# Decoder layer on eight cores: bias reads of slots 4 to 31 issued by ScalarE in its own transfer queue

## The chip, the cores and the metric

The kernel runs on the 8 cores of one Trainium2 chip. Each core computes 8 of the 64 sequences with all weights; no core talks to another. Every engine of a core (TensorE "PE", VectorE "DVE", ScalarE "ACT", GpSimd "POOL", SyncE "SP") has its own program, runs it in order, and is held by semaphores. The metric is the device time of the slowest core in microseconds.

## What is computed

One post-norm decoder layer in float32 on 64 sequences of 128 tokens with 256 features: self-attention with a learned relative bias, cross-attention with 16 heads, and a mixture of 8 experts of which 2 are taken, each followed by a residual sum and a layer norm. Only the relative bias matters for the change:

```python
R = (X @ Wr + br).reshape(b, t, h, nb).transpose(0, 2, 1, 3)
d = jnp.arange(t)[:, None] - jnp.arange(t)[None, :]
D_ntT = jnp.where(valid[None, :, :], b_nd[:, jnp.clip(d, 0, maxlen - 1)], 0.0)
extra = jnp.einsum('bhtn,ntp->bhtp', R, D_ntT)
logits = jnp.einsum('bhtd,bhpd->bhtp', Q, K) / math.sqrt(dq) + bias + extra
```

## The kernel before

A core handles its 8 sequences as 4 groups of two. Attention is cut into 64 **slots** of four heads (two heads times two sequences for self-attention, kind "A"; kind "B" is cross-attention). The slots run in the order A of group 0 (slots 0 to 7), A of group 1 (8 to 15), B of group 0 (16 to 23), A of group 2 (24 to 31), B of group 1, A of group 3 (40 to 47), B of group 2, B of group 3. The A slots alone, counted through, have the **bias numbers** 0 to 31, written 8g + m for slot m of group g; bias numbers 16 to 23 are slots 24 to 31, and 24 to 31 are slots 40 to 47.

The program is a hand-written table of steps (`STEPS`, lines 52 to 148) from -7 to 68. In step t every engine runs its own share: PE computes the scores of slots t + 1 and t + 2 (every other step, L797) and transposes the probabilities of slot t (`turn`, L812); DVE adds the bias to the scores of slot t + 1 (`mask`, L1260; the tile `low` is its row minimum), copies the transposed probabilities of slot t (L1280) and inverts the sums of slot t + 1 (`inv`, L1269); ACT takes the exponentials of slot t + 1 (`exps`, L947); POOL scales them (`normalise`, L1368). Round this the table places the projections (items such as Q/3@1: third piece of Q of group 1), whose PSUM results ACT copies out (L891 Q, L902 K, L907 V, L914 R, L923, L964).

The bias of a slot is a matrix whose rows are shifted against each other. PE multiplies (L693), DVE writes the product into one of two tiles `c_s` (item C, L1077), SP writes that to HBM with a padded row (`bias_write`, item BW, L511, tile `bias_scratch`) and reads it back with a row one element shorter, which shifts it (`bias_read`, item BR, L500), into one of three tiles `bias`. The read waits until its own write has landed (`bias_w[m]`) and until the mask three bias numbers earlier is done (`masked["A"]`), since it overwrites that tile. The mask waits for the read (`bias_r[m]`). Item C of a later slot waits for the write of the slot two before (`bias_w`), which frees its `c_s`.

SP issues every transfer of the kernel, in the order of the table: weights (item TW, L478), inputs (TX, L493; LDX, L554), constants (TC: L523 the projection bias, L530 the projection weights `wp_s`), bias writes and reads, and the outputs (ST, L558). A wait of one holds up all that follow. ACT issues none.

Of the kernel before, what the change touches and what calls it, by code (L numbers as in the profile page):

```python
# [169 lines left out]

SPLITS = 7 + 12

DIRECT = (("R", 0, 0), ("R", 1, 0), ("Q", 0, 0), ("K", 0, 0))

SPLIT_ON_POOL = (4, 6)
# [2 lines left out]
def decoder_kernel(nc, x, x_t, ctx_t, wq, bq, wk, wv, wproj, bproj, wr, br, b_diag,  # L178
                   xwq_t, xwk_t, xwv_t, xwo_t, wg_t, wfc_t, wpj_t, consts, out):
    B, T, E = x.shape  # L180
# [13 lines left out]
    ROW = 4 * T + 16  # L194
# [17 lines left out]
    def slot(k):  # L212

        return (*halves[k // HALF], k % HALF) if 0 <= k < SLOTS else None
# [12 lines left out]
    scratch = nc.dram_tensor("bias_scratch", [8, T * ROW], F32, kind="Internal").ap()  # L227

    with ExitStack() as es:
        def sb(name, cols, dt=F32, parts=P):  # L230
            return es.enter_context(nc.sbuf_tensor(name, [parts, cols], dt))
# [4 lines left out]
        def sem(name):  # L236
            return es.enter_context(nc.semaphore(name))
# [33 lines left out]
        bias = [sb(f"bias{j}", 4 * T) for j in range(3)]  # L271
# [44 lines left out]
        masked = {h: sem(f"masked_{h}") for h in "AB"}  # L316
# [22 lines left out]
        bias_w = [sem(f"bias_w{k}") for k in range(8)]  # L339
        bias_r = [sem(f"bias_r{k}") for k in range(8)]  # L340
# [5 lines left out]
        euler_set = sem("euler_set")  # L346
        const_pool, const_dve, const_act = sem("const_pool"), sem("const_dve"), sem("const_act")

        dve_passed, pool_passed, sp_passed, te_passed = (sem(f"{e}_passed") for e in ("dve", "pool", "sp", "te"))

        def need(eng, s, value):

            if value > 0:
                eng.wait_ge(s, value)

        def passed(eng, mark):
            eng.sem_inc(mark, 1)
# [20 lines left out]
        def x3_of(g):  # L378

            return xn if g < NG - 1 else y  # L380
# [85 lines left out]
        def _(sp):  # L466
# [13 lines left out]
            def load_raw(it):  # L480
                what, _, g = it
                back = before(raw_users, it)
                if g == 1 and what == "XS":

                    sp.wait_ge(pe["R"], 2)
                    sp.wait_ge(pe["K"], 1)
                if back:

                    hi, lo = (x_split, x_split_lo) if back[0] == "XS" else (c_split, c_split_lo)
                    sp.wait_ge(hi, back[2] + 1)  # L490
                    sp.wait_ge(lo, back[2] + 1)
                src, done = (xt_g[g], ld_xt) if what == "XS" else (ct_g[g], ld_ct)
                sp.dma_start(raw[:, :].rearrange("p (k n) -> p k n", k=KC), src).then_inc(done, 16)  # L493
# [39 lines left out]
            for t in range(FIRST, END):  # L533
                for it in [it for part in table.get(t, ([], [], [])) for it in part]:
                    what, n, g = it
                    if what == "TX":
                        load_raw(raw_users[n])
                    elif what == "TW":
                        load_w(n)
                    elif what == "TC":  # L540
                        load_const(n)
                    elif what == "BW":
                        bias_write(it)
                    elif what == "BR":
                        bias_read(it)
                    elif what == "LDX":
                        back = before(xn_users, it)
                        if back:

                            if back[0] == "WPN":  # L550
                                sp.wait_ge(ev["WP"], back[2] + 1)
                            else:
                                sp.wait_ge(st_out, 16 * (back[2] + 1))
                        sp.dma_start(xn[:, :].rearrange("p (s e) -> p s e", s=2), x_g[g]).then_inc(ld_xn, 16)  # L554
                    elif what == "ST":
                        ss = seqs(it)
                        sp.wait_ge(ln_done[2], g + n + 1)
                        sp.dma_start(out_g[g][:, ss[0]:ss[-1] + 1, :],  # L558
                                     x3_of(g)[:, ss[0] * E:(ss[-1] + 1) * E].rearrange("p (s e) -> p s e", e=E)).then_inc(st_out, 16)
# [4 lines left out]
        def _(te):  # L564
# [50 lines left out]
            def item(it):  # L615
                what, n, g = it
                if it in DIRECT:
                    direct(it)
# [245 lines left out]
        def _(act):  # L864
# [5 lines left out]
            def item(it):  # L870
# [12 lines left out]
                elif what == "Q":  # L883
# [6 lines left out]
                    for j in range(2):  # L890
                        last = nc.scalar.activation(q_t[:, (n % 2) * 512 + j * N2:(n % 2) * 512 + (j + 1) * N2],  # L891
                                                    F[:, j * N2:(j + 1) * N2], ACT.Identity,
                                                    bias=bq_s[:, 2 * n + j:2 * n + j + 1],
                                                    scale=-1.0 / 8.0 if it in DIRECT else 1.0)
                    last.then_inc(ev["Q"], 1)
# [76 lines left out]
            def place(it, t):  # L972

                if it[0] == "WEIGH":
                    av(t - 2)
                else:
                    item(it)

            for t in range(FIRST, END):
                first, second, third = table.get(t, ([], [], []))  # L980
                if t % 2:
                    for it in first:
                        item(it)
                    exps(t + 1)
                else:
                    exps(t + 1)
                    for it in first:
                        place(it, t)
                for it in second + third:
                    place(it, t)  # L990


        @block.vector
# [445 lines left out]
```

## Time and profile before

| | us |
|---|---|
| median of 3 runs | 342.43 (340.89 to 344.03) |
| the profiled execution | 342.94 |
| its span on the slowest core, core 5 | 341.1 |
| the eight cores' spans | 335.0 to 341.1 |

| engine | busy us | share of the span |
|---|---|---|
| PE | 318.5 | 93% |
| DVE | 236.1 | 69% |
| ACT | 203.0 | 60% |
| POOL | 122.7 | 36% |

The profiled execution's own time is 1.8 us more than the span of its slowest core, which runs from the first to the last instruction. Engines' busy times overlap; issuing a transfer is not counted as busy. A row of the timeline gives the start, the duration, the engine (SPq is SP's queue), the line, the operation with what it writes and reads, how many, and in brackets how long the engine stood idle before it and what ended that.

### The profile page before, as it was taken

The page shows a single profiled execution, that of the slowest core. Times are in us where ns is not written, and L with a number is a line of the kernel's source. Part 1 is how long each engine was busy: PE and PEld are TensorE (multiplying, and loading weights), DVE is VectorE, ACT ScalarE, POOL GpSimd, SP SyncE. Part 2 cuts the span into 40 slices and gives each one's busy share as a digit, 9 for nine tenths or more (in the row PEclk, how much of TensorE's full clock was granted, in tenths as well). Part 3 has the DMA queues.
Part 4 walks back from the last instruction along what each step waited for, and adds up shares of the span by engine and source line. Part 5 has one row for each costly group of instructions (what it writes and reads, how often), then busy time and mean ns, then how long its engine had stood idle before and what let it go on. Part 6 is the DMA issues. An engine that isn't in the chain of part 4 may idle for free.

```text
span 341.1 us, 8489 instructions; the slowest of 8 cores (335.0 to 341.1 us)
## 1 busy us (share of the span) xinstructions
PE 318.5 (93%) x2852; PEld 288.6 (85%) x2852; DVE 236.1 (69%) x978; ACT 203.0 (60%) x692; POOL 122.7 (36%) x137
## 2 busy tenths in 40 slices
PE   1798998999999999999999999999999998999993
PEld 1587987989988889899988899999798987888993
DVE  1495666676857576677677786467868758886784
ACT  3465586746685476576663796468538973782110
POOL 1024522441424152243243353333344554356132
PEclk9969999999999999999999999999999999999999
DMA  7977656786600211731130051330010000000001
GB/s 181 227 216 203 186 170 176 253 223 214 169 2 3 62 65 51 233 89 38 45 116 0 34 145 44 116 81 27 25 38 3 2 1 3 33 0 2 3 0 62
DMA packets 19799, 30.19 MB, mean 89 GB/s; under 512 B 2230, under 2 KB 8886, under 8 KB 19758
## 3 DMA queue, kind: packets, MB, share of 16 engines
q1 hardware_dynamic: 19758, 29.67, 29.8%
q8 instruction: 23, 0.38, 0.5%
q14 instruction: 18, 0.15, 0.2%
HBM read 19.96 MB, written 9.70 MB: 87 GB/s over the span
## 4 chain that ended last, share of the span: by engine, by line
PE 70%; DMA 9%; DVE 8%; ACT 5%; issue 3%; POOL 3%; SPq 2%; POOLq 0%; DVEq 0%; ACTq 0%
PE ps_f L583 10%; PE ps_f L584 9%; PE ps_f L585 9%; PE ps_mo L652 8%; PE ps_s L797 8%; PE ps_t L812 7%; PE ps_mo L638 4%; PE ps_av L835 4%; PE ps_av L841 4%; DMA bias_scratch<-c_s 4%; DMA at<-in_wq 3%; ACT prob L947 2%; PE ps_f L693 2%; DVE prob_t L1280 2%; DMA raw<-in_x_t 2%
## 5 line engine op out<-in xcount | busy, mean ns | idle before, releaser
L947 ACT ACTIVATE prob<-prob,low 128x128 f32<-128x128 f32 x256 | 99.6, 391 | 61.2 <-DVE low L1260 60.8
L1368 POOL TENSOR_TENSOR prob<-prob,inv 128x512 f32<-128x512 f32 x64 | 66.8, 1044 | 138.8 <-DVE inv L1269 138.8
L1280 DVE COPY prob_t<-ps_t 128x512 f32<-128x512 f32 x64 | 44.0, 687 | 23.7 <-PE ps_t L812 17.9
L947 ACT ACTIVATION_READ_ACCUMULATOR prob<-prob,low 128x1 f32 x256 | 48.0, 187 | 0.0
L812 PE MATMUL ps_t<-const,prob 128*128 128x128 f32 x256 | 40.3, 280 | 2.9 <-POOL prob L1368 2.6
L812 PEld LDWEIGHTS ps_t<-const,prob 128*128 128x128 f32 x256 | 28.1, 140 | 8.9 <-POOL prob L1368 5.2
L1260 DVE CUSTOM_DVE_ANT_0 prob<-ps_s,bias 128x128 f32<-128x128 f32 x128 | 29.3, 285 | 6.4 <-PE ps_s L797 4.0
L1260 DVE CUSTOM_DVE_ANT_0 prob<-ps_s,const 128x128 f32<-128x128 f32 x128 | 29.3, 284 | 6.1 <-PE ps_s L797 5.7
L652 PE MATMUL ps_mo<-wp_s,at 128*128 128x256 f32 x128 | 29.4, 382 | 0.0
L1077 DVE TENSOR_TENSOR c_s<-const,ps_f 128x512 f32<-128x512 f32 x32 | 21.5, 679 | 11.3 <-PE ps_f L693 7.7
L652 PEld LDWEIGHTS ps_mo<-wp_s,at 128*128 128x128 f32 x128 | 23.7, 190 | 3.4
L583 PE MATMUL ps_f<-x_t_hi,wfc_s_hi 128*128 128x256 f32 (+1 forms) x80 | 23.0, 288 | 0.4 <-ACT at L937 0.4
L584 PE MATMUL ps_f<-x_t_lo,wfc_s_hi 128*128 128x256 f32 (+1 forms) x80 | 22.3, 278 | 0.0
L585 PE MATMUL ps_f<-x_t_hi,wfc_s_lo 128*128 128x256 f32 (+1 forms) x80 | 22.2, 278 | 0.0
L1260 DVE DVE_READ_ACCUMULATOR2_ANT low<- 128x1 f32 x256 | 21.2, 83 | 0.0
L583 PE MATMUL ps_f<-wv_s_hi,xt_hi 128*128 128x256 f32 x64 | 19.0, 297 | 0.3 <-ACT k_t L902 0.3
L583 PE MATMUL ps_f<-xt_hi,wq_s_hi 128*128 128x256 f32 x60 | 18.5, 309 | 0.4 <-issue 0.4
L797 PE MATMUL ps_s<-kx,qx 32*128 32x128 f32 x256 | 18.6, 283 | 0.4 <-ACT qx L927 0.2
L797 PE MATMUL ps_s<-k_t,qkv 64*128 64x128 f32 x256 | 18.6, 285 | 0.0
L797 PEld LDWEIGHTS ps_s<-kx,qx 32*128 32x128 f32 x256 | 15.6, 186 | 3.1 <-issue 2.2
L584 PE MATMUL ps_f<-wv_s_lo,xt_hi 128*128 128x256 f32 x64 | 18.0, 281 | 0.0
L585 PE MATMUL ps_f<-wv_s_hi,xt_lo 128*128 128x256 f32 x64 | 17.9, 280 | 0.0
(188 smaller groups left out, 897.0 us busy)
## 6 DMA issues: line engine op xcount, KB each, us to landing
bias_scratch<-c_s SPq DMA_DIRECT2D x32, 264.0 KB, 3.3
bias<-bias_scratch SPq DMA_DIRECT2D x32, 256.0 KB, 3.5
raw<-in_x_t SPq DMA_DIRECT2D x4, 256.0 KB, 4.4
at<-in_wv SPq DMA_DIRECT2D x2, 512.0 KB, 7.7
wp_s<-in_wproj SPq DMA_DIRECT2D x2, 512.0 KB, 5.8
xn<-in_x SPq DMA_DIRECT2D x4, 256.0 KB, 3.8
x<-in_wfc_t SPq DMA_DIRECT2D x4, 256.0 KB, 4.4
raw<-in_ctx_t SPq DMA_DIRECT2D x4, 256.0 KB, 4.2
```

Source lines behind the costliest of these rows:

```text
L583: nc.tensor.matmul(out_ap, stationary(0), moving(0), start=first, stop=False)
L584: nc.tensor.matmul(out_ap, stationary(0), moving(1), start=False, stop=False)
L585: return nc.tensor.matmul(out_ap, stationary(1), moving(0), start=False, stop=last)
L638: last = nc.tensor.matmul(outs[:, s * E:(s + 1) * E], h[a][:, e * N2 + s * T:e * N2 + (s + 1) * T], cols(wpj_s[b], 2 * m + e, E), start=(m ...
L652: last = nc.tensor.matmul(MOB[:, n * E:(n + 1) * E], at[:, c * N2 + n * T:c * N2 + (n + 1) * T], wp_s[:, c * E:(c + 1) * E], start=c == 0, ...
L797: last = nc.tensor.matmul(S[(k + j) % 2][:, h * T:(h + 1) * T], lhs, rhs, start=True, stop=True)
L812: last = nc.tensor.transpose(TP[:, h * T:(h + 1) * T], prob[k % 2][:, h * T:(h + 1) * T], ident[:, :])
L947: nc.scalar.activation(p[:, h * T:(h + 1) * T], p[:, h * T:(h + 1) * T], ACT.Exp, bias=low[k % 2][:, h:h + 1], scale=-1.0, accum_out=total ...
L1077: nc.vector.tensor_tensor(c_s[n % 2][:, 0:4 * T].rearrange("p (h t) -> p h t", h=4), cmask[:, :].unsqueeze(1).to_broadcast([P, 4, T]), F[: ...
L1260: nc.vector.tensor_tensor_reduce(prob[k % 2][:, h * T:(h + 1) * T], S[k % 2][:, h * T:(h + 1) * T], add, 1.0, 3.0e38, ALU.add, ALU.min, lo ...
L1280: nc.vector.tensor_copy(prob_t[k % 2][:, :], TP[:, :]).then_inc(prob_out[kind], 1)
L1368: nc.gpsimd.tensor_tensor(p, p, inv[k % 2][:, :].unsqueeze(2).to_broadcast([P, 4, T]), ALU.mult).then_inc(normed[kind], 1)
```

## The change

SP issues the reads of bias numbers 0 to 3 only. Those of 4 to 31 are issued by ACT: at the end of its step t, behind all its items of that step, ACT issues the read for slot t + 3 if that is an A slot. The three waits and the tile are the same, and the transfer goes into ACT's own queue. `act_passed` is a marker that stands between two waits.

```diff
+READS_ON_SP = 4
...
-                    elif what == "BR":
+                    elif what == "BR" and 8 * g + n < READS_ON_SP:
                         bias_read(it)
...
+            def bias_read(k):
+                if not slot(k) or slot(k)[0] != "A":
+                    return
+                _, g, m = slot(k)
+                if 8 * g + m < READS_ON_SP:
+                    return
+                act.wait_ge(bias_w[m], 16 * (g + 1))
+                passed(act, act_passed)
+                need(act, masked["A"], 4 * (8 * g + m - 3) + 4)
+                act.dma_start(bias[(8 * g + m) % 3][:, :],
+                              scratch[m, T - 1:T - 1 + T * (ROW - 1)].rearrange("(t w) -> t w", w=ROW - 1)[:, 0:4 * T]
+                              ).then_inc(bias_r[m], 16)
...
                 for it in second + third:
                     place(it, t)
+                bias_read(t + 3)
```

SP's queue in steps -1 to 4, before: two bias writes, the reads of bias numbers 3 to 6 round half of `wp_s`, the last cross-attention weight, the projection bias, two writes, and the read of number 7.

```order
L511 DMA bias_scratch<-c_s 128x528 x2
L500 DMA bias<-bias_scratch 128x512 x3
L530 DMA wp_s<-in_wproj 128x4x256
L500 DMA bias<-bias_scratch 128x512
L478 DMA x_1<-in_xwv_t 128x2x256
L523 DMA bproj_s<-in_bproj 128x256
L511 DMA bias_scratch<-c_s 128x528 x2
L500 DMA bias<-bias_scratch 128x512
L554 DMA xn<-in_x 128x2x256
```

The same place now (line numbers are one higher):

```order
L512 DMA bias_scratch<-c_s 128x528 x2
L501 DMA bias<-bias_scratch 128x512
L531 DMA wp_s<-in_wproj 128x4x256
L479 DMA x_1<-in_xwv_t 128x2x256
L524 DMA bproj_s<-in_bproj 128x256
L512 DMA bias_scratch<-c_s 128x528 x2
L555 DMA xn<-in_x 128x2x256
```

Of the three reads in a row one is left; `wp_s` stands directly behind it, and nothing stands between the two writes and `xn`.

ACT's queue at the end of step 11 and in step 12, before: V and the transposed X1 are copied out, then K (the last item of step 11), then the exponentials of slot 13 and an attention output.

```order
L907 ACTIVATE qkv<-ps_f 128x512
L923 ACTIVATE x_t_hi<-ps_f 128x512
L902 ACTIVATE k_t<-ps_f 128x512
L947 ACTIVATE prob,total<-prob,low 128x128 x4
L964 ACTIVATE at<-ps_av 128x2x2x128
L947 ACTIVATE prob,total<-prob,low 128x128 x4
```

The same place now:

```order
L908 ACTIVATE qkv<-ps_f 128x512
L924 ACTIVATE x_t_hi<-ps_f 128x512
L903 ACTIVATE k_t<-ps_f 128x512
L990 DMA bias<-bias_scratch 128x512
L948 ACTIVATE prob,total<-prob,low 128x128 x4
L965 ACTIVATE at<-ps_av 128x2x2x128
L990 DMA bias<-bias_scratch 128x512
L948 ACTIVATE prob,total<-prob,low 128x128 x4
```

The read for slot 14 stands behind the copy of K and ahead of the exponentials of slot 13; the read for slot 15 stands one step later.

## Rows read from the trace of the kernel before

**Rows 1.** The page: its head and the chain that ended last, by engine.

```profile
span 341.1 us, 8489 instructions; the slowest of 8 cores (335.0 to 341.1 us)
...
PE 70%; DMA 9%; DVE 8%; ACT 5%; issue 3%; POOL 3%; SPq 2%; POOLq 0%; DVEq 0%; ACTq 0%
```

**Rows 2.** Windows, core 5: stretch, length, PE, PEld, DVE, ACT, POOL, clock, DMA, GB/s.

```profile
40.00:240.00 200.00, 197.47 (x1842) 179.34 (x1842) 140.14 (x597) 130.42 (x474) 69.28 (x70) 1.00 0.35 104
```

**Rows 3.** Waits of SP's queue, core 5: waiter, releaser, total us, times, longest.

```profile
SPq L500 <- DVE low L1260: 23.1, 12, 4.7
```

**Rows 4.** Timeline of SP's queue, core 5, 37 to 50 us.

```profile
37.26 2.78 SPq L500 DMA_DIRECT2D bias<-bias_scratch  x3
40.09 0.43 SPq L530 DMA_DIRECT2D wp_s<-in_wproj  x1
...
45.94 2.08 SPq L523 DMA_DIRECT2D bproj_s<-in_bproj  x1
48.13 0.84 SPq L511 DMA_DIRECT2D bias_scratch<-c_s  x2
```

**Rows 5.** Timeline of SP's queue, core 1, the same two transfers.

```profile
38.69 0.43 SPq L530 DMA_DIRECT2D wp_s<-in_wproj  x1
...
44.36 2.51 SPq L523 DMA_DIRECT2D bproj_s<-in_bproj  x1
```

**Rows 6.** Timeline of SP's queue, core 0, the same two transfers.

```profile
34.60 0.43 SPq L530 DMA_DIRECT2D wp_s<-in_wproj  x1
...
41.59 0.46 SPq L523 DMA_DIRECT2D bproj_s<-in_bproj  x1
```

**Rows 7.** Timeline of DVE, core 5: the product of bias number 9.

```profile
53.08 0.69 DVE L1077 TENSOR_TENSOR c_s<-const,ps_f 128x512 f32<-128x512 f32 x1 [3.21 <-DMA bias_scratch<-c_s]
```

**Rows 8.** Timeline of PE, core 5: slot 5 is transposed, then V of group 0.

```profile
57.62 0.66 PE L812 MATMUL ps_t<-const,prob 128*128 128x128 f32 x4 [0.85 <-POOL prob L1368]
...
58.84 0.38 PE L583 MATMUL ps_f<-wv_s_hi,xt_hi 128*128 128x256 f32 x1 [0.34 <-ACT k_t L902]
```

**Rows 9.** Line 500 on core 5, all 32 reads: issue ns min/median/max, landing.

```profile
L500 SPq DMA_DIRECT2D bias<-bias_scratch x32: 319/327/1267, 21.2 to 228.9; - x32
...
DMA to landing us min/median/max: 2.5/3.5/6.5
```

**Rows 10.** Line 500 on core 5, the six reads from 200 to 235 us.

```profile
DMA to landing us min/median/max: 2.6/2.8/3.0
```

**Rows 11.** Line 500 on core 5, the two reads from 56 to 60 us.

```profile
DMA to landing us min/median/max: 5.0/5.6/6.2
```

**Rows 12.** Timeline of core 5 round slot 14: ACT, DVE, POOL and PE.

```profile
93.40 0.60 ACT L902 ACTIVATE k_t<-ps_f 128x512 f32<-128x512 f32 x1 [0.81 <-PE ps_f L585]
...
96.27 0.29 DVE L1260 CUSTOM_DVE_ANT_0 prob<-ps_s,bias 128x128 f32<-128x128 f32 x1 [0.49 <-PE ps_s L797]
...
99.01 1.04 POOL L1368 TENSOR_TENSOR prob<-prob,inv 128x512 f32<-128x512 f32 x1 [2.11 <-DVE inv L1269]
...
100.49 0.33 PE L812 MATMUL ps_t<-const,prob 128*128 128x128 f32 x1
```

**Rows 13.** Timeline of core 5 round slot 31: the same four engines.

```profile
161.65 0.60 ACT L907 ACTIVATE qkv<-ps_f 128x512 f32<-128x512 f32 x1 [1.40 <-PE ps_f L585]
...
165.19 0.29 DVE L1260 CUSTOM_DVE_ANT_0 prob<-ps_s,bias 128x128 f32<-128x128 f32 x1
...
168.87 1.04 POOL L1368 TENSOR_TENSOR prob<-prob,inv 128x512 f32<-128x512 f32 x1 [2.63 <-DVE inv L1269]
...
170.04 0.49 PE L812 MATMUL ps_t<-const,prob 128*128 128x128 f32 x3
```

**Rows 14.** Timeline of core 5 round slot 47: ACT, DVE and PE.

```profile
233.52 0.59 ACT L923 ACTIVATE x_t_hi<-ps_f 128x512 fp32r<-128x512 f32 x1
...
237.02 0.29 DVE L1260 CUSTOM_DVE_ANT_0 prob<-ps_s,bias 128x128 f32<-128x128 f32 x1
...
241.23 0.33 PE L812 MATMUL ps_t<-const,prob 128*128 128x128 f32 x1 [0.66 <-POOL prob L1368]
```

More of the change, by code:

```diff
@@ L347, in decoder_kernel @@
         const_pool, const_dve, const_act = sem("const_pool"), sem("const_dve"), sem("const_act")
-        dve_passed, pool_passed, sp_passed, te_passed = (sem(f"{e}_passed") for e in ("dve", "pool", "sp", "te"))
+        dve_passed, pool_passed, sp_passed, te_passed, act_passed = (sem(f"{e}_passed") for e in ("dve", "pool", "sp", "te", "act"))
         def need(eng, s, value):
```

## The prediction

> **What bounds the kernel now.** I read the page first, then the busy time by windows, then the waits of SP's queue, and last the timeline round single reads. The page's chain runs 70% over PE and only 2% over SP's queue [rows 1]. From 40 to 240 us, which is where all the moved reads are needed, PE is busy for 197.47 of 200 us [rows 2]. So PE has 2.53 us there to win back, 0.7% of the time, and no change of transfers can bring more unless it also changes the work or the clock (1.00 over the stretch). ACT is busy for 130.42 us of the same 200, and so has 69.6 us idle. What the change takes from SP is plain in SP's waits: the reads held SP's queue for 23.1 us in 12 waits for a mask that would free a bias tile [rows 3]. That is a large wait on an engine off the path. The question is what stood behind it, and whether ACT's reads come in time.
>
> **What SP gains.** 28 issues leave SP's queue, 319 to 327 ns each at the least and in the middle [rows 9], some 9 us, and the 23.1 us of waits. SP's queue is mostly waiting for data to write, so the time itself is worth nothing; only a transfer that was late for an engine can give something. I found one. On core 5, the slowest, the issue of the projection bias holds SP for 2.08 us, and the write of bias number 7 behind it starts at 48.13 [rows 4]. DVE stands idle for 3.21 us until that write has landed and freed `c_s`, and starts the next product at 53.08 [rows 7]. Behind that product on DVE stand the copy and the inversion for slots 4 and 5, so POOL is late with slot 5, PE waits 0.85 us for it at 57.62, and 0.34 us more for the copy of K that is late in turn [rows 8]: 1.19 us of the 2.53.
>
> Why is that issue long? Between the issue of the half of `wp_s` and it lie 5.85 us on core 5 (45.94 - 40.09) [rows 4], 5.67 us on core 1, where it takes 2.51 us [rows 5], and 6.99 us on core 0, where it takes 0.46 us [rows 6]. So it is long where `wp_s`, 512 KB, was issued under 6 us before: the queue is still full of it and of what was issued after it. Now the reads of numbers 4 to 6 are gone. `wp_s` follows the read of number 3 directly, at the time when three reads began to go out, so about 2.4 us earlier on core 5 (the three took 2.78 us [rows 4], less one issue of 0.32). The weight ahead of the projection bias waits for DVE and not for SP, and stays. The distance becomes some 8 us, more than core 0's. I take 0.46 us: the write starts 1.6 us earlier, DVE's product at about 51.5, slot 5 reaches PE before PE needs it, and both PE waits go. Bounds: 0 if the issue stays long, 1.19 us if both waits go. I take 0.9 us, since the next slowest cores have a little less to gain and the slowest counts.
>
> The Trainium skill weighs against this part. "DMA: Bandwidth & Descriptors", section "Issuing engines are not separate DMA queues", says that transfers of all issuers end on the same 16 engines and interleave, and that several issuers save only the sequencer's time, which is small beside the transfer. By that rule nothing lands sooner, and the sum would be 0.9 us higher. The trace does not contradict it: what the rows show is just such an issue, long enough to be on the path.
>
> **What ACT pays to issue.** Before, ACT issued nothing, so the price on ACT is unknown. The nearest rows are SP's reads: 0.32 us at the least, 1.27 us at the most, where the queue was full [rows 9]. ACT's own queue holds at most one or two reads, so I take 0.32 us, 28 times 9 us; at 1.27 us it would be 36 us. Both fit into the 69.6 us idle [rows 2], if the idle time stands where it is wanted. What is queued behind is the next step's ACT work, above all the exponentials of slot t + 2. At slot 14's read they follow at once, the copy of K being issued at 93.40; there slot 13 is up to 0.32 us later, less than the slack of 0.44 us that slot 14 shows behind it [rows 12]. A delay of 1.27 us would pass that slack, so the upper bound is some 0.8 us at each such place. The lower bound is 0: the queue is in order, so an issue cannot speed up what follows it. I take 0, since the write and the mask that the read waits for are some microseconds past at the places that I looked at.
>
> **When the reads come.** They used to be issued early. Now each leaves at the end of ACT's step t and must be there when DVE masks slot t + 3, in step t + 2. With odd slots the mask stands first in DVE's step, so the lead is little over one step. The three tightest places, from the end of ACT's last work to the mask: slot 14, 94.00 to 96.27, 2.27 us [rows 12]; slot 31, 162.25 to 165.19, 2.94 us [rows 13]; slot 47, 234.11 to 237.02, 2.91 us [rows 14]. From issue to landing, a read took 2.6 to 3.0 us, 2.8 in the middle, when little else moved [rows 10], 3.5 over all reads [rows 9], 5.0 to 6.2 among the weight loads [rows 11]. At all three places the weights are in, so I take 2.8, plus 0.1 for a wait to be seen. Slot 14's mask is then 0.6 us late, slots 31 and 47 on time.
>
> What a late mask costs on PE is what passes the slack at the transpose. Slot 14: POOL ends at 100.05, PE comes at 100.49, slack 0.44 [rows 12]. Slot 31: 169.91 and 170.04, 0.13 [rows 13]. Slot 47: PE already waits 0.66 us for POOL, slack 0 [rows 14]. So with a landing L after the end of ACT's work, PE loses (L - 2.71) + (L - 3.07) + (L - 2.91), each where positive. At 2.9 that is 0.2 us; at 3.5, 1.8 us; at 4.0, 3.3 us; at 5.6, the middle of the busy reads, 8.1 us; nothing if ACT's sequencer issues while ACT still computes. I take 0.3 us. The early slots have reads among the loads, but there the lead includes waits that are longer or, at slot 5, DVE stands behind the late write in any case.
>
> **The sum.** 342.94 (the profiled execution, 1.8 us above its span) - 0.9 + 0 + 0.3 = 342.3 us. The median of the three runs, 342.43, is 0.5 us below the profiled one, inside their spread of 340.89 to 344.03, so this is no change. About 1% (3.4 us) is what a measurement of this kernel can tell from none.
>
> **Rivals.**
> - Late reads decide, and the kernel is slower. Place: masks of slots 14, 31 and 47 and others like them on DVE, then POOL and PE's transpose. For it: the lead is as short as the landing. Against: the six quiet reads stay within 3.0 us. It passes 1% if L reaches about 4.4 us, counted with the early gain (1.69 + 1.33 + 1.49 - 0.9 = 3.6): 346.5 us. Chance 0.13; 0.05 more that L lies between 3.5 and 4.4, with 343.8 to 346.5.
> - The reads only change hands: the issue of the projection bias stays long, nothing lands earlier. Then 342.94 + 0.3 = 343.2 us. For it: the same bytes move. Against: the distances of three cores agree with the length of the issue. Chance 0.26.
> - ACT is held while SP's issue is held. On core 5 the read of number 5 leaves ACT at about 46.1, in the middle of SP's 2.08 us [rows 4], and would hold ACT until 48.0, with the exponentials of slot 4 behind it, 1.1 us late, and about 0.7 us of that on PE if the early gain fails too: 342.94 + 0.7 + 0.3 = 343.9 us. Against: it hits only where both issue at once, and SP's long issue should go. Chance 0.05. "Perfetto Trace Analysis", section "DMA Instruction — HWDGE (DVE, Sync)", states such a lock: the generator of descriptors is taken for exclusive use until all are made. No run so far shows it between two engines, as ACT issued nothing.
> - Faster by over 1%: 3.4 us is more than the 2.53 us that PE stands idle, so the clock or the loads before 40 us would have to differ. Chance 0.04.
>
> The forecast has the rest, 0.47, with 341.2 to 343.6 as its own range. Slower by over 1% takes 0.13 from late reads and 0.01 from the other cases: 0.14. Faster 0.04, no change 0.82. The range reaches down to both PE waits gone and a run at the low end of the three, 340.4, and up to a landing of 4.1 us, 345.6 (342.94 - 0.9 + 1.39 + 1.03 + 1.19).
>
> **What would show it.** Right: the issue of the projection bias takes about 0.5 us on the slow cores, DVE's 3.21 us of idle shrink to about 1.6, PE no longer waits for POOL at slot 5; ACT's issues take 0.32 us, land within 2.6 to 3.0 us from 90 us on, and DVE waits for a bias read at slot 14 alone, for under 0.7 us. Wrong: issues on ACT of over 1 us, DVE's masks waiting for reads at many slots, PE's idle time from 40 to 240 us growing above 2.5 us, or a PE clock below 1.00 in that stretch.

## The result and the profile after

| | before | after |
|---|---|---|
| median of 15 runs, us | 343.36 (340.89 to 346.45) | 345.85 (344.73 to 347.4) |
| ratio | | 1.0076 [1.0053 to 1.0098] |
| profiled execution, us | 342.94 | 345.85 |
| cores' spans in it, us | 335.0 to 341.1 | 335.0 to 344.0 |

The kernel became 0.8% slower. That is within the 1% called no change, but surely not 1.000, on the other side of the forecast of 342.3, and 0.25 us above the range. Executions in which the cores of one die ran at a clearly lower clock, and so some per cent longer, are left out of every ratio here.

From the page of the kernel after: the head, the busy times, the chain by engine, and two lines of the transfers (number, size, median us to landing).

```profile
span 344.0 us, 8489 instructions; the slowest of 8 cores (335.0 to 344.0 us)
...
PE 320.3 (93%) x2852; PEld 290.7 (85%) x2852; DVE 236.9 (69%) x978; ACT 204.0 (59%) x692; POOL 122.4 (36%) x137
...
PE 72%; DVE 8%; DMA 7%; ACT 5%; issue 4%; POOL 2%; SPq 1%; POOLq 0%; DVEq 0%; ACTq 0%
...
bias<-bias_scratch ACTq DMA_DIRECT2D x28, 256.0 KB, 3.2
...
bias<-bias_scratch SPq DMA_DIRECT2D x4, 256.0 KB, 4.4
```

The shares hardly move [rows 1]. ACT is in no trouble: 28 reads in its queue, and 0% of the chain there. Line 990, ACT's reads, on core 1 (issue in ns, min/median/max; then us to landing):

```profile
L990 ACTq DMA_DIRECT2D bias<-bias_scratch x28: 326/326/343, 38.1 to 233.1; - x28
...
DMA to landing us min/median/max: 2.6/3.2/6.4
```

The same line for the eight reads from 200 to 235 us, where [rows 10] had 2.6/2.8/3.0 for SP's:

```profile
DMA to landing us min/median/max: 2.6/2.9/3.5
```

And slot 14, the tightest place of the prediction, in the timeline of core 1:

```profile
93.39 0.33 ACTq L990 DMA_DIRECT2D bias<-bias_scratch  x1
...
96.26 0.29 DVE L1276 CUSTOM_DVE_ANT_0 prob<-ps_s,bias 128x128 f32<-128x128 f32 x1 [0.56 <-DMA bias<-bias_scratch]
```

The mask comes 2.87 us after the issue and at the time that it had before [rows 12]; DVE stood idle 0.49 us there then, 0.56 us now. So neither issuing nor the late slots cost anything that shows. Measured over the eight cores of each profiled execution, from the first transpose of slot 9 to that of slot 24 takes 64.90 us before and 64.94 after, from there to slot 47 100.70 and 100.69. The stretch from slot 3 to slot 9, some 44 to 72 us, is another matter: 27.21 and 29.04. **In this pair of executions, all that the eight cores lost on the mean was lost there.** Of these 1.83 us, 0.98 are PE's longer idle time (1.30 and 0.32 on the mean), and an estimated 0.64 are a lower TensorE clock on two cores (10.24 us at half the clock, which costs half of them, over eight cores). Core 4 shows it best. Its timeline of both issuing queues, then of the engines:

```profile
43.82 1.38 SPq L524 DMA_DIRECT2D bproj_s<-in_bproj  x1
43.91 0.33 ACTq L990 DMA_DIRECT2D bias<-bias_scratch  x1
45.31 0.84 SPq L512 DMA_DIRECT2D bias_scratch<-c_s  x2
46.20 0.43 SPq L555 DMA_DIRECT2D xn<-in_x  x1
...
51.20 0.29 DVE L1276 CUSTOM_DVE_ANT_0 prob<-ps_s,bias 128x128 f32<-128x128 f32 x1 [3.71 <-issue]
...
52.24 2.08 PE L798 MATMUL ps_s<-k_t,qkv 64*128 64x128 f32 x16 [2.75 <-DVE low L1276]
53.45 0.69 DVE L1093 TENSOR_TENSOR c_s<-const,ps_f 128x512 f32<-128x512 f32 x1 [1.32 <-DMA bias_scratch<-c_s]
```

ACT's read at 43.91 is that of bias number 5, with this landing:

```profile
DMA to landing us min/median/max: 7.1/7.1/7.1
```

It landed at 51.05 (43.91 + 7.14), and the mask of slot 5 began at 51.20. The row calls the releaser "issue", but DVE had nothing else left to wait for: 3.71 us idle, then PE idle 2.75. The writes of numbers 7 and 8 at 45.31 landed no faster:

```profile
DMA to landing us min/median/max: 8.1/8.2/8.3
```

On core 5 before, the first of the two took 4.9 us (from 48.13 to the product at 53.08, which waits for it [rows 4, 7]). Then the clock: windows of core 4, columns as in [rows 2].

```profile
48.00:52.00 4.00, 1.49 (x20) 1.07 (x17) 0.80 (x7) 0.46 (x3) 0.61 (x1) 0.99 0.94 107
52.00:56.00 4.00, 3.76 (x24) 3.57 (x25) 2.65 (x7) 3.43 (x12) 0.00 (x0) 0.50 0.97 328
56.00:60.00 4.00, 4.00 (x25) 4.00 (x25) 1.64 (x11) 2.73 (x10) 2.28 (x2) 0.66 0.81 150
```

The DMA engines are busy for 94% of 48 to 52 us, PE for 1.49 us of 4; and behind that idle time the granted clock is 0.50, the lower level of 1.2 GHz, so that PE's work takes twice as long just when it could catch up. Before, no core's clock fell between 24 and 235 us.

Core 1 is the slowest, but not because of this stretch: its clock stays up there, and slots 3 to 9 take 28.52 us, 28.45 before. What makes it 3 us longer than core 1 was before (344.0 and 340.9) lies elsewhere, 1.13 us ahead of slot 3 and 1.62 us behind slot 47; its clock was at 0.50 for 3.4 us from 27 us on (before: from 16 us on), and for 6.8 us from 242 us on in place of 3.4. Next is core 4 with 343.4 us, which has the loss shown above. On core 1 the waits of [rows 7, 8] are all still there. SP to 48 us, then DVE and PE:

```profile
37.55 0.45 SPq L531 DMA_DIRECT2D wp_s<-in_wproj  x1
...
45.50 0.46 SPq L524 DMA_DIRECT2D bproj_s<-in_bproj  x1
46.06 0.84 SPq L512 DMA_DIRECT2D bias_scratch<-c_s  x2
46.95 0.49 SPq L555 DMA_DIRECT2D xn<-in_x  x1
...
52.74 0.69 DVE L1093 TENSOR_TENSOR c_s<-const,ps_f 128x512 f32<-128x512 f32 x1 [2.78 <-DMA bias_scratch<-c_s]
...
57.27 0.66 PE L813 MATMUL ps_t<-const,prob 128*128 128x128 f32 x4 [0.91 <-POOL prob L1384]
...
58.51 0.38 PE L584 MATMUL ps_f<-wv_s_hi,xt_hi 128*128 128x256 f32 x1 [0.35 <-ACT k_t L903]
```

The projection bias is issued in 0.46 us, where it took 2.51 [rows 5], just as forecast. But the write behind it takes 6.6 us, and DVE still waits.

### The profile page after: what moved, and what is told of

It is laid out like the page before. It is cut to its first block, busy times and chain, and to the rows that moved or that the text cites. A ratio compares the mean times of both kernels' runs of the same rounds, so it can differ in the third digit from the quotient of the medians.

```text
span 344.0 us, 8489 instructions; the slowest of 8 cores (335.0 to 344.0 us)
## 1 busy us (share of the span) xinstructions
PE 320.3 (93%) x2852; PEld 290.7 (85%) x2852; DVE 236.9 (69%) x978; ACT 204.0 (59%) x692; POOL 122.4 (36%) x137
## 4 chain that ended last, share of the span: by engine, by line
PE 72%; DVE 8%; DMA 7%; ACT 5%; issue 4%; POOL 2%; SPq 1%; POOLq 0%; DVEq 0%; ACTq 0%
PE ps_f L584 10%; PE ps_f L585 9%; PE ps_f L586 9%; PE ps_mo L653 8%; PE ps_s L798 8%; PE ps_t L813 7%; PE ps_mo L639 4%; PE ps_av L836 4%; PE ps_av L842 4%; DMA at<-in_wq 3%; ACT prob L948 3%; DMA bias<-bias_scratch 3%; PE ps_f L694 2%; DVE prob_t L1296 2%; DMA at<-in_wv 2%
## 5 line engine op out<-in xcount | busy, mean ns | idle before, releaser
L584 PE MATMUL ps_f<-x_t_hi,wfc_s_hi 128*128 128x256 f32 (+1 forms) x80 | 23.1, 288 | 0.4 <-ACT at L938 0.4
L836 PE MATMUL ps_av<-prob_t,qkv 128*64 128x128 f32 x256 | 18.4, 288 | 0.0
```

What stands on the lines that cost most here:

```text
L584: nc.tensor.matmul(out_ap, stationary(0), moving(0), start=first, stop=False)
L836: last = nc.tensor.matmul(AV[64 * j:64 * j + 64, h * T:(h + 1) * T], v_s[:, col:col + DQ], rhs, start=True, stop=True)
```

## The experiments

Each kernel ran 6 to 15 times beside the kernel before. "Write 7" is the write of bias number 7, "read 5" the read of number 5. The table has means over the eight cores of the one profiled execution of each kernel, from the traces: landing of write 7 and DVE's idle time ahead of the product that waits for it; for reads 5 and 8 the time from issue to mask (lead), the landing, and DVE's idle time ahead of the mask; the same idle time for read 3; and the time from slot 3 to slot 9. A lead includes the wait: what the read had without one is the lead less the idle time, so read 5 after the change had 3.64 us (4.69 - 1.05), against a landing of 4.50. The times of the table are those of one execution of each kernel, and single cores differ by several us; the ratio goes by many executions. All in us.

| kernel | ratio [95%] | write 7: lands, DVE idle | read 5: lead, lands, idle | read 8 | read 3: idle | slots 3 to 9 |
|---|---|---|---|---|---|---|
| before | 1 | 4.18, 1.62 | 10.19, 4.84, 0 | 7.40, 6.10, 0.16 | 1.61 | 27.21 |
| after | 1.0076 [1.0053, 1.0098] | 5.82, 1.80 | 4.69, 4.50, 1.05 | 5.90, 5.49, 0.55 | 1.69 | 29.04 |
| 8 to 31 on ACT | 1.0005 [0.9973, 1.0036] | 4.21, 1.51 | 10.20, 4.70, 0 | 6.19, 6.03, 1.23 | 1.53 | 27.90 |
| 9 to 31 on ACT | 1.0005 [0.9968, 1.0041] | 4.49, 1.72 | 10.11, 4.67, 0 | 7.51, 6.20, 0.14 | 1.52 | 27.30 |
| 4 to 7 on ACT | 1.0059 [1.0022, 1.0097] | 5.99, 1.71 | 4.59, 4.22, 1.00 | 7.41, 5.29, 0.28 | 1.73 | 28.57 |
| SP: xn early | 1.0083 [1.0054, 1.0112] | 4.58, 1.40 | 10.08, 4.58, 0 | 7.77, 5.28, 0.32 | 1.12 | 27.81 |
| SP: reads late | 1.0127 [1.0094, 1.0160] | 5.33, 0.05 | 5.24, 5.08, 2.65 | 7.56, 5.54, 0.19 | 1.03 | 29.35 |
| SP: bias later | 0.9994 [0.9969, 1.0020] | 3.79, 0.12 | 10.44, 4.75, 0 | 7.88, 5.81, 0 | 1.70 | 26.75 |
| hold | 1.0041 [1.0007, 1.0075] | 4.65, 1.15 | 3.99, 3.73, 0.41 | 6.26, 6.06, 0.93 | 1.48 | 28.09 |
| 4, 5, 6 ahead | 1.0060 [1.0027, 1.0092] | 5.00, 2.27 | 9.70, 4.29, 0 | 5.93, 5.68, 0.84 | 2.18 | 27.94 |
| both | 1.0040 [1.0014, 1.0067] | 4.62, 1.76 | 10.48, 5.12, 0 | 6.14, 5.98, 1.13 | 2.09 | 27.96 |
| 4, 5, 6, 8 ahead | 1.0025 [0.9991, 1.0060] | 5.63, 2.79 | 10.07, 4.84, 0 | 9.90, 5.83, 0.26 | 2.52 | 28.22 |
| the same and hold | 1.0044 [1.0012, 1.0077] | 4.55, 1.87 | 10.00, 4.76, 0 | 10.01, 6.15, 0.12 | 2.41 | 27.58 |
| 5, 6, 8 ahead | 1.0083 [1.0049, 1.0117] | 5.62, 3.02 | 9.63, 5.02, 0 | 10.04, 5.01, 0.29 | 1.70 | 28.65 |
| the same and hold | 1.0032 [0.9995, 1.0070] | 4.75, 1.61 | 9.84, 5.65, 0 | 10.08, 5.83, 0.07 | 1.35 | 27.25 |
| ... and bias later | 1.0003 [0.9976, 1.0030] | 4.82, 0.82 | 9.54, 5.06, 0 | 10.71, 6.38, 0.11 | 1.03 | 27.24 |

### Which reads cost: 8 to 31, 4 to 7, 9 to 31 on ACT

```diff
-READS_ON_SP = 4
+READS_ON_SP = 8
```

> Only the reads of bias numbers 8 to 31 go from ScalarE; 0 to 7 stay on SP, whose queue up to the write of number 8 is that of before. Theory (the loss of the change arises between 40 and 60 us, where the reads of 5 and 6 leave late, at about 45 and 48 us, together with the writes of 7 and 8 and the earlier load of xn; DVE and PE then stand still and in some cores the TensorE clock falls to half): the loss goes, ratio to before 0.998 to 1.003, no core with a clock fall between 45 and 65 us, slot 5's transpose as in before. Rival 1 (24 issues on ScalarE cost time all along the span): most of the loss stays, 24 of 28 parts, ratio about 1.006. Rival 2 (reads of 8 and 9 among the weight loads come late): ratio 1.002 to 1.005, with DVE waiting for the read at slots 8 and 9.

1.0005. The other part:

```diff
-elif what == "BR" and 8 * g + n < READS_ON_SP:
+elif what == "BR" and not 4 <= 8 * g + n < 8:
...
-if 8 * g + m < READS_ON_SP:
+if not 4 <= 8 * g + m < 8:
```

> Only the reads of bias numbers 4 to 7 go from ScalarE, the 24 others from SP as before. Theory: the whole loss is here, ratio 1.005 to 1.010, DVE idle over 1 us before the mask of slot 5, the write of number 7 landing 6 to 8 us after its issue in place of under 5. Rival 1 (price of the issues on ScalarE): 4 of 28 parts of the loss, ratio about 1.001. Rival 2 (reads of 8 and 9): ratio about 1.002.

1.0059. So the reads of 4 to 7 make most of the loss, and the 24 reads from 8 on make none that the time shows. The trace of the first run shows one thing more: core 4, with read 8 issued by ACT at 55.89, timeline:

```profile
55.89 0.34 ACTq L990 DMA_DIRECT2D bias<-bias_scratch  x1
...
63.47 0.29 DVE L1276 CUSTOM_DVE_ANT_0 prob<-ps_s,bias 128x128 f32<-128x128 f32 x1 [2.65 <-DMA bias<-bias_scratch]
...
65.39 0.38 PE L584 MATMUL ps_f<-xt_hi,wq_s_hi 128*128 128x256 f32 x1 [1.66 <-DVE c_s L1093]
```

Read 8 landed 7.4 us after its issue, and mask and PE waited for it. Giving this one back to SP (`READS_ON_SP = 9`):

> The changed kernel with ACT issuing only the reads of bias numbers 9 to 31; SP issues 0 to 8. Theory: with reads 8 to 31 on ACT, the read of number 8 was issued some 5 us ahead of its mask and took 5 to 7.4 us among the weight loads, so that the step from slot 8 to slot 9 was 0.87 us longer on the mean of the cores; from number 9 on the lead is long enough or the landing short. With read 8 back on SP that step is as before (0.0 longer), the mean span over the 8 cores is within 0.2 us of before (it was 0.4 above with 8 to 31), ratio 0.998 to 1.001. Rival, that ACT's issues or the second queue cost a little everywhere: 0.3 to 0.5 us stay.

(The step meant in this text is the one from slot 7 to slot 8.) It is 0.09 us longer than its shortest in place of 0.87, and DVE's idle time ahead of mask 8 is 0.14 in place of 1.23. On core 4 read 8 now leaves SP early enough; timeline:

```profile
53.71 0.39 SPq L501 DMA_DIRECT2D bias<-bias_scratch  x1
...
60.95 0.29 DVE L1276 CUSTOM_DVE_ANT_0 prob<-ps_s,bias 128x128 f32<-128x128 f32 x1
```

It took 6.5 us (6.20 on the mean of the cores, 6.03 from ACT), with a lead of 7.24 (60.95 - 53.71), and DVE does not wait. The ratios of the two kernels, both 1.0005, do not tell them apart; the rows do. From number 9 on, ACT's reads cost nothing that the rows or the time show.

### Without ACT: the two movements on SP alone

xn directly behind writes 7 and 8, all reads on SP (a cut; LDX@0 also leaves step 4):

```diff
-3: ("SCORE TC/4@0 BW/7@0", "RS/1@1 R/2@1", "BW/0@1"),
+3: ("SCORE TC/4@0 BW/7@0", "RS/1@1 R/2@1", "BW/0@1 LDX@0"),
```

> The kernel before, all reads on SP, with xn issued ahead of the read of bias number 7, so directly behind writes 7 and 8 as in the changed kernel. One of the two causes alone, without ACT. Theory: write 7 takes about 0.5 to 1 us longer to land than the 4.2 us of before, DVE waits that much longer for it, the mean span over the 8 cores goes from 338.0 to about 338.5 to 339.2 and the ratio to 1.001 to 1.004. Rival, that only ACT's reads matter: write 7 lands in 4.2 us, 1.000.

1.0083. But the edit does more than send xn early. The item LDX is also POOL's, which adds the projection bias to xn (L1339), and POOL's sum moved with it: from behind its scaling for slot 5 (L1368) to ahead of it. After the change it stands behind, as before. Core 5, timeline:

```profile
51.41 1.84 POOL L1339 TENSOR_TENSOR xn<-xn,bproj_s 128x512 f32<-128x512 f32 x1 [3.66 <-DMA xn<-in_x]
52.01 1.79 DVE L1000 SCALAR_TENSOR_TENSOR xwv_s_lo<-x,xwv_s_hi 128x512 fp32r<-128x512 f32 x1
54.56 1.04 POOL L1368 TENSOR_TENSOR prob<-prob,inv 128x512 f32<-128x512 f32 x1 [1.32 <-DVE inv L1269]
55.66 0.66 PE L812 MATMUL ps_t<-const,prob 128*128 128x128 f32 x4 [1.30 <-POOL prob L1368]
```

While POOL adds, DVE's operation takes 1.79 us; in the 16 other traces of this study this operation and the one like it ahead of it never take over 0.69 on any core. Here one of the two takes 1.44 to 1.81 us on six cores, and the five of them with 1.78 and more are the five on which PE waits at slot 5. The inversion for slot 5 stands behind it on DVE. The write itself lands 0.4 us later (4.58 and 4.18), and DVE's idle time for it is no longer than before (1.40 and 1.62). So 1.0083 is the price of both, and this run does not tell what xn's load alone costs. Slots 3 to 9 take 0.6 us longer in its profile, while the time lost 2.8 us (342.81 × 0.0083): the profiled execution, at 342.65 us, is the shortest of the eight. Then the reads 5 and 6 at about the time when ACT would issue them, with POOL's order as before:

```diff
-1: ("", "RS/0@1 SCORE BR/5@0 Q/3@0", ""),
-2: ("TC/6@0 C/7@0 BR/6@0", ...
-3: ("SCORE TC/4@0 BW/7@0", "RS/1@1 R/2@1", "BW/0@1"),
+1: ("", "RS/0@1 SCORE Q/3@0", ""),
+2: ("TC/6@0 C/7@0", ...
+3: ("SCORE TC/4@0 BR/5@0 BW/7@0", "RS/1@1 R/2@1", "BW/0@1 BR/6@0"),
```

> The kernel before, all reads on SP, with the read of number 5 moved directly ahead of write 7 and that of number 6 directly behind write 8; xn stays behind the read of number 7. The other cause alone, without ACT: the reads leave when ACT would issue them, and the half of wp_s goes out earlier, as in the changed kernel. Theory: the projection bias is issued in about 0.5 us on all cores, but read 5 and write 7 move at the same time, DVE stands idle 0.5 to 1 us before the mask of slot 5, mean span over the cores 338.6 to 339.3, ratio 1.002 to 1.005. Rival, that it is the second queue that slows the write and not the time of the reads: read 5 is in time, write 7 takes 4.2 us or less, 0.997 to 1.000.

1.0127, worse than the change itself. Core 6, timeline:

```profile
44.72 0.36 SPq L500 DMA_DIRECT2D bias<-bias_scratch  x1
45.19 0.84 SPq L511 DMA_DIRECT2D bias_scratch<-c_s  x2
...
50.89 0.29 DVE L1260 CUSTOM_DVE_ANT_0 prob<-ps_s,bias 128x128 f32<-128x128 f32 x1 [4.47 <-issue]
```

Read 5 took 6.0 us. DVE was ready for it 1.70 us after its issue (6.17 - 4.47) and stood idle for 4.47. On the mean this read leaves 1.1 us later than from ACT, measured against slot 3 (0.77 and 1.90 us ahead of its transpose), so the run costs more than the change does. But it leaves ACT out: a read that is sent late costs without ACT and without its queue.

### The early gain by itself

```diff
-3: ("SCORE TC/4@0 BW/7@0", "RS/1@1 R/2@1", "BW/0@1"),
+3: ("SCORE BW/7@0", "RS/1@1 R/2@1", "BW/0@1 TC/4@0"),
```

> The kernel before, with the projection bias issued by SP behind the writes of bias numbers 7 and 8 (it stood ahead of them); it is needed much later. The term of 0.9 us of the prediction by itself: write 7 no longer stands behind an issue of 0.5 to 2.5 us and begins up to 2 us earlier, with everything else in its old place. If that issue cost PE time, as the prediction has it: DVE's idle time before the product of number 9 falls from 3.2 to about 1.6 us on the cores where the issue was long, 0.997 to 0.999 of before (0.4 to 0.9 us less), and the mean span over the 8 cores falls by 0.3 to 0.6 us from 338.0. Rival, that the landing of write 7 is set by what else moves: it begins earlier and lands no earlier, 1.000.

The wait goes, the time stays: 0.9994. Core 1, timeline, with the write first and the projection bias behind it; DVE's idle time, 2.84 us on this core before, is 0.38:

```profile
42.83 1.15 SPq L511 DMA_DIRECT2D bias_scratch<-c_s  x2
...
44.03 0.49 SPq L523 DMA_DIRECT2D bproj_s<-in_bproj  x1
...
47.52 0.69 DVE L1077 TENSOR_TENSOR c_s<-const,ps_f 128x512 f32<-128x512 f32 x1 [0.38 <-DMA bias_scratch<-c_s]
```

All eight cores go from slot 3 to slot 9 in 26.67 to 26.81 us; before, two of them took 28.4. Over the 11 and 23 executions behind this ratio, the eight cores' spans are 337.78 us on the mean, and 337.79 before. Later on this core PE waits where it did not before:

```profile
79.67 0.63 ACT L868 ACTIVATE wpj_s_hi<-x 128x512 fp32r<-128x512 f32 x1 [3.93 <-DMA x<-in_wpj_t]
...
82.93 0.39 PE L583 MATMUL ps_f<-wv_s_hi,xt_hi 128*128 128x256 f32 x1 [0.41 <-DVE c_s L1077]
```

ACT waits for a weight that is still loading, DVE for ACT's half of it (2.78 us idle), and the product behind that on DVE, for which PE waits, is late. Slots 9 to 24 take 65.29 us on the mean, 64.90 before: 0.39 of the 0.46 us are gone again in these profiled executions. With reads 9 to 31 on ACT as well:

> A version that might beat both: reads 9 to 31 on ACT, and the projection bias behind the writes of numbers 7 and 8. The move of the projection bias alone took DVE's wait for write 7 away (0.1 us on the mean instead of 1.6) and gave 0.45 us back later, at slots 11 and 12, where split weights were late on two of eight cores: 0.9994. If SP, freed of the reads, issues those weights sooner, the gain stays: 0.996 to 0.999. If they are bound by their buffers or the transfers themselves, it is 0.999 to 1.001.

0.9991 [0.9960 to 1.0022]; slots 9 to 24 took 64.99 there. The best version of the study, and not to be told from before.

### Mending the change

SP waits for the landing of write 7 where its read stood, so that xn keeps its distance ("hold"):

```diff
+elif what == "BR" and (n, g) == (7, 0):
+    sp.wait_ge(bias_w[n], 16)
```

> The changed kernel, but SP again waits, where the read of number 7 stood, until the write of number 7 has landed, and so issues the load of xn some 7 us later, as before. If the earlier load of xn is what makes the write of 7 land late: the write lands within 5 us, DVE's product of number 9 comes 1 to 3 us earlier than in the changed kernel, and half or more of the loss goes, ratio to before 1.000 to 1.004. If the late reads of 5 and 6 make it: the write still takes 6 us or more and the ratio stays at 1.006 to 1.009.

1.0041. Instead, reads 4, 5 and 6 a step earlier:

```diff
-bias_read(t + 3)
+bias_read(t + 4 if 0 <= t <= 2 else t + 3 if t > 3 else -1)
```

> The changed kernel, but ScalarE issues the reads of 4, 5 and 6 one step earlier (four slots ahead); all others as in the changed kernel. If the lateness of the reads of 5 and 6 makes the loss (mask of slot 5 late, and both in the way of the write of 7): read 5 leaves at about 39 us and lands by 44, no wait at slot 5, the write of 7 lands in under 6 us, ratio 0.998 to 1.003. If the earlier load of xn makes it: the write stays late by 2 us or more, ratio 1.004 to 1.008.

1.0060: the wait for read 5 is gone, the time is not back. Both:

> The changed kernel with both mends of the last runs: SP waits for the landing of write 7 at the place where its read stood (so xn keeps its old distance), and ACT issues the reads of numbers 4, 5 and 6 a step earlier. Theory of two causes (xn sent into the landing of write 7; reads 5 and 6 sent at the same time as it): each mend alone took about 1 to 1.2 us from the mean span over the 8 cores (340.5 with the change, 339.3 and 339.5 with one mend, 338.0 before), so both should give about 338.2 to 338.5 and a ratio of 0.999 to 1.002, DVE without idle time before the mask of slot 5, write 7 landing within 4.2 to 4.5 us. Rival, one cause that both mends ease by chance, or a cost of ACT's own issues: it stays at 1.003 to 1.005 with a mean span of about 339.3.

1.0040. The theory that two causes add up fell here: together they brought no more than the hold alone. Two more waits appear in the table: read 8, and read 3, which DVE awaits 2.1 us in place of 1.6. Read 8 in step 4 as well, with and without the hold (a cut; step 5 then leaves it out):

```diff
+bias_read(8 if t == 4 else -1)
```

> The changed kernel with all three mends: xn held until write 7 has landed, the reads of 4, 5 and 6 a step earlier, and that of number 8 a step earlier too; all reads 4 to 31 on ACT. Theory of late early reads: the two mends together stayed at a ratio of 1.004 because of the read of number 8 (0.76 us at slot 8) and of the 0.5 us at slots 5 and 6 that before has as well; with number 8 in time the mean span over the 8 cores is 338.0 to 338.5 (339.2 without), the ratio 0.999 to 1.002. Rival, that something else in the stretch from 40 to 70 us is slower with ACT's reads: 1.003 to 1.005.

> The same without the hold: reads 4, 5, 6 and 8 a step earlier, xn directly behind the writes. Tells what xn alone is worth beside ACT's reads. If xn's early start costs as it did on SP alone (1.4 us of the mean span, 1.008), this run stays 0.5 to 1.4 us of the mean span over the one with the hold, with DVE waiting 0.5 us longer for write 7; ratio 1.002 to 1.006. If only the late reads count, both runs are equal.

Read 8 is in time in both, and the ratios are 1.0044 and 1.0025: no gain, and of xn nothing can be told. The second run also shows what an issue on ACT can cost: on cores 1 and 6 ACT's issue of read 8, directly behind that of read 7, took 1.31 and 1.42 us, and ACT stood idle there for 4.05 and 2.56 us, its wait for write 7 included. What both have worse than before is read 3, by 0.8 to 0.9 us: read 4 now leaves ahead of it, and its landing takes 5.1 and 5.4 us in place of 4.3. So number 4 stays where the change has it (in place of `bias_read(t + 3)`):

```diff
+for k in {1: (4, 5), 2: (6,), 4: (7, 8)}.get(t, (t + 3,) if t > 5 else ()):
+    bias_read(k)
```

> All reads 4 to 31 on ACT, xn held until write 7 has landed, numbers 5, 6 and 8 a step earlier, number 4 where the change has it. Theory of lead against landing: the mask of slot 3 waits 1.6 us for read 3 as before (2.4 with number 4 early), the masks of slots 5 and 8 find their reads landed, so nothing is left of the loss: ratio 0.998 to 1.001, mean span over the 8 cores within 0.3 us of before. Rival, that reads from ACT's queue slow the writes or the loads of this stretch whatever their time: 1.003 to 1.005 stays, with DVE waiting longer for write 7 than 1.6 us.

1.0032 [0.9995 to 1.0070], and the stretch from slot 3 to 9 is 27.25 us, as before. Without the hold:

> The same without the hold, xn directly behind the writes of 7 and 8. If xn in the landing of write 7 costs, as it did with all reads on SP (1.0083): write 7 lands in 5.5 us instead of 4.5, DVE waits 1 us longer for it, ratio 1.003 to 1.007. If it costs nothing here, it equals the run with the hold.

1.0083, on five executions: with every read in time, the hold is worth about 0.5% (1.0083 / 1.0032), and the two intervals overlap. The mean of the cores' spans is 1.06 and 0.36 us above before (5 and 10 executions). POOL's order is that of before in both, so only the time of the load differs. Core 4 of it, timeline, and a window behind it:

```profile
44.72 1.14 SPq L512 DMA_DIRECT2D bias_scratch<-c_s  x2
45.91 0.46 SPq L555 DMA_DIRECT2D xn<-in_x  x1
...
52.04 0.69 DVE L1094 TENSOR_TENSOR c_s<-const,ps_f 128x512 f32<-128x512 f32 x1 [4.55 <-DMA bias_scratch<-c_s]
...
53.21 0.60 ACT L908 ACTIVATE qkv<-ps_f 128x512 f32<-128x512 f32 x1 [2.43 <-DMA bias_scratch<-c_s]
```

```profile
56.00:60.00 4.00, 3.27 (x16) 2.98 (x17) 2.41 (x14) 4.00 (x20) 2.79 (x3) 0.64 0.90 263
```

The writes took 7.2 us, DVE waited 4.55 us, and ACT too: its own read of number 7 waits for write 7 at the end of step 4, and the copy of V behind it was 2.43 us late (on three cores ACT stands idle there for 1.52 to 2.67 us). PE then waited 2.12 us, and the clock fell to 0.64 on the mean of that window. Last, the hold and the later projection bias:

> The first of these with the projection bias behind the writes of 7 and 8: write 7 starts earlier, DVE's wait for it falls under 0.5 us. If the first run is at 1.000, this one is at 0.997 to 1.000 (the move alone gave 0.9994 with the reads on SP). If the first run stays at 1.004 because write 7 lands late, this one comes to 1.000 to 1.002, since the wait for it is what it shortens.

1.0003 [0.9976 to 1.0030]: all reads from 4 on issued by ACT, at the time of before.

## Why the prediction was wrong

- **The bound**, PE with 2.53 us idle from 40 to 240 us, was a bound on the gain, and no gain put it to the test. It was none on the loss: core 4 lost PE time to waits and then to the lower clock.
- **The price of an issue on ACT**: 0.32 us was right, and nothing was lost from slot 9 to slot 47: the 224 issues of the eight cores took 0.33 to 0.36 us. That the wait ahead of an issue is always over did not hold at number 7: on core 5 ACT stood idle for 1.15 us until write 7 had landed.
- **The late slots 14, 31 and 47**: right as far as it goes. Reads land in 2.6 to 3.5 us, and ACT issues up to 0.9 us before its engine's last operation of the step ends (core 1: issue at 233.14, the copy of the transposed input ends at 234.05), the case named in half a sentence ("if ACT's sequencer issues while ACT still computes").
- **The early slots**: the step that failed. "The early slots have reads among the loads, but there the lead includes waits that are longer or, at slot 5, DVE stands behind the late write in any case." The table shows what stood in its place. Read 5 had 3.64 us until DVE was ready for its mask, in place of 10.19, and landed in 4.50 on the mean and 7.14 on core 4; read 8 had 5.35 (5.90 - 0.55) in place of 7.24 (7.40 - 0.16), and landed in 5.49. [rows 11] had 5.0 to 6.2 for reads among the loads, and the comparison that was made at three late places was not made here. The formula was right, the places were wrong. At slot 5 DVE does not wait for the write "in any case": the mask stands ahead of that product, and on core 4 it cost DVE 3.71 us and PE 2.75. That late reads cost is shown on SP too, by 1.0127.
- **What leaves SP's queue**: the second step that failed. The prediction counted SP's waits for a mask, 23.1 us [rows 3], and took them as worth nothing but the late issue. The wait that mattered is another: the read of number 7 waited for write 7 to land, and xn stood behind it. Core 5 before:

```profile
48.13 0.84 SPq L511 DMA_DIRECT2D bias_scratch<-c_s  x2
53.07 0.32 SPq L500 DMA_DIRECT2D bias<-bias_scratch  x1
53.44 0.43 SPq L554 DMA_DIRECT2D xn<-in_x  x1
```

On the mean xn left 4.6 us behind write 7, after the change 0.9. Four pairs of kernels differ by the hold alone, and in all four write 7 lands later without it: 5.82 and 4.65, 5.00 and 4.62, 5.63 and 4.55, 5.62 and 4.75 us. The time follows in three of them (1.0076 and 1.0041, 1.0060 and 1.0040, 1.0083 and 1.0032) and not in the fourth (1.0025 and 1.0044), and the intervals overlap in each, so its price is not settled.

- **The early gain of 0.9 us** did not come. On core 1 the issue fell from 2.51 to 0.46 us and the write began 0.9 us earlier, and landed 1.5 us later (52.64 and 51.17). On the eight cores the issue takes 0.96 us in place of 1.27, and on four of them it is longer than before. That distance from `wp_s` sets the length is not borne out: core 4 had 7.26 us of it and 1.38 us of issue. By itself, on SP, the move took the wait away, and left the mean span where it was (337.78 and 337.79); for the slowest core, 0.9994 with its interval of -1.1 to +0.7 us neither shows nor excludes 0.9. Most of what slots 3 to 9 gained was given back by slot 24.
- **The rule against it** did better than the sum. "DMA: Bandwidth & Descriptors", section "Issuing engines are not separate DMA queues", in the Trainium skill, says that the transfers of all issuers share the 16 engines. By it the write does not land sooner, and the trace agrees: sent 0.6 us earlier on the mean (44.47 and 45.11; slot 3 itself came 0.3 us earlier), it landed 1.0 us later (5.82 - 4.18 - 0.64).
- **The rivals.** Late reads had 0.18 and a time that holds the result (343.8 to 346.5), for the right kind of reason at the wrong slots. The case that reads only change hands is out: they change their time too. ACT held by SP's issue is out: on core 4 ACT issued in 0.33 us at 43.91, inside SP's 1.38 us, and of the 104 issues of ACT in all traces that begin inside one of SP of over 0.6 us none takes over 0.35. Faster by over 1% is out by the time. The lock that "Perfetto Trace Analysis", section "DMA Instruction — HWDGE (DVE, Sync)", of the Trainium skill states shows in no run between these two engines.
- **Left open**: how the loss of the change divides. The hold takes away about half (1.0041), mends of the reads without the hold gave 1.0060, 1.0025 and 1.0083, which only overlapping intervals reconcile, and what stays at 1.0032 may be nothing. That late reads cost, and that a load sent into the landing of the writes delays them, is shown; the share of each, and of ACT's own wait for write 7, is not.

## What to carry to other kernels

A wait in a queue is also a brake on what stands behind it: when a waiting transfer leaves the queue, list what will now go out earlier, and into whose landing. For a transfer that now leaves later, compare the time it has with the landing that the trace shows at that very place, for each such transfer, in the loaded stretch first. When an experiment moves one item of a shared table, look for every engine that takes part in it: here a move of a load took a sum of POOL with it. And a wait that is taken off one stretch is a gain only if the next loads are in time for it.

## What the runs showed of the hardware

One 256 KB load sent 1.1 us behind the first of two writes, in place of 4.8, made that write land in 5.62 us in place of 4.75 on the mean, and DVE's wait for it nearly twice as long (3.02 and 1.61). Reads of the same size landed in 2.6 to 3.5 us from 200 us on (core 1 after the change), and in 3.7 to 6.4 us on the mean of the cores among the loads (reads 5 and 8 in the table).

Stalls of PE in that stretch were in part followed by the lower clock level: those of 2.75 and 2.13 us on cores 4 and 5 after the change, and of 2.12 and 1.27 us on cores 4 and 7 of the run with 5, 6 and 8 ahead without the hold, for 3.4 to 6.8 us each; one of 2.11 us on core 5 of the latter was not.

ACT's issue of a transfer took 0.33 us and began up to 0.9 us before its engine's last operation of the step ended, and so cost the engine nothing visible until it met a wait; in three cases, all of a read directly behind another one in ACT's queue, it took 1.24 to 1.42 us. And an operation of DVE that takes 0.69 us took 1.44 to 1.81 us on six cores while POOL added the projection bias to xn.
